# A recommendation tower with pairwise field products: gathers, folds and the splitting of two product chunks rearranged

### What does this kernel compute?

```python
e = jnp.stack([tbl_0[ids[:, 0]], ..., tbl_38[ids[:, 38]]], axis=1)      # 2048 x 39 x 16
def layer(x0, xk, W, b):
    out = jnp.einsum('bhd,bmd,shm->bsd', xk, x0, W) + b[None, :, None]
    return jax.nn.relu(out)
x1 = layer(e, e, W1, b1)         # W1: 128 x 39 x 39
x2 = layer(e, x1, W2, b2)        # W2: 128 x 128 x 39
z = jnp.concatenate([x1.sum(axis=-1), x2.sum(axis=-1)], axis=-1)
h = jnp.concatenate([z, dense_ctx], axis=1)
h = jnp.maximum(h @ W_top1 + b_top1, 0.0)
h = jnp.maximum(h @ W_top2 + b_top2, 0.0)
y = h @ W_top3
```

### Which lines change?

Chunks 2 and 3 are taken out of SPLIT: they are used whole in f32, and their high and low parts are no longer made. The next tile's gathers go over slabs 7 to 15 (24 tables) and slabs 0 to 5 of the tile after (15 tables), where all 39 went over slabs 3 to 15. The copy, turning and keeping of the fields move from the first quarter to the second (in the first tile as in the others), the product of the rest from slab 6 to slab 10, its split to slab 11. Chunk 0 of the quarter after next is multiplied in slab 2 of a quarter, where it was in slab 3. Folds stand later in a slab and take one step fewer, of which one is twice as wide. SyncE spreads quarter 0 of the next tile ahead of the loads of the rest.

```diff
@@ -28,7 +28,7 @@
 ONES, OTHERS = 2, 3
 CHUNKS = ONES * OTHERS
 CHUNK_SHIFTS = 3
-SPLIT = (2, 3, 4, 5)
+SPLIT = (4, 5)
 NS = len(SPLIT)
 SHIFTED = CHUNK_SHIFTS * FIELDS
 EXTRA = P - SHIFTED
@@ -65,44 +65,41 @@
 LANES = HALF // S2 + D_LANES
 MORE = 4 * S2
 FOLDED = LANES - MORE // S2 - 5
-FOLDS = QDIMS + 5
-FIELDS_AT = (0, 2, 4)
-TURN_AT = (0, 3, 2)
-KEEP_AT = (0, 3, 4)
-FIRST_FIELDS_AT = (1, 3, 4)
-FIRST_TURN_AT = (2, 0, 2)
-FIRST_KEEP_AT = (2, 0, 4)
-LATER_AT = (1, 4)
-SOONER_AT = (1, 4)
+FOLDS = QDIMS + 4
+FIELDS_AT = (1, 2, 4)
+TURN_AT = (1, 3, 2)
+KEEP_AT = (1, 3, 4)
+LATER_AT = (3, 4)
+SOONER_AT = (3, 4)
 USE_ORDER = [0, 1, 2, 3, CHUNKS, 4, 5]
-PAIRS_AT = {(3, 9): (2, 0), (0, 1): (1, 1), (0, 3): (1, 2), (0, 6): (1, 3), (1, 1): (1, 4), (1, 3): (1, 5)}
-USE_AT = {(0, 6): (1, 0), (1, 1): (1, 1), (1, 4): (1, 2), (1, 6): (1, 3), (1, 8): (1, CHUNKS),
+PAIRS_AT = {(2, 1): (2, 0), (0, 1): (1, 1), (0, 3): (1, 2), (0, 6): (1, 3), (1, 1): (1, 4), (1, 3): (1, 5)}
+USE_AT = {(3, 7): (2, 0), (0, 6): (1, 1), (1, 4): (1, 2), (1, 6): (1, 3), (1, 8): (1, CHUNKS),
           (2, 2): (1, 4), (2, 5): (1, 5)}
-HIGH_AT = {(0, 7): (1, 2), (1, 0): (1, 3), (1, 5): (1, 4), (1, 7): (1, 5)}
-LOW_AT = {(0, 9): (1, 2), (1, 1): (1, 3), (1, 6): (1, 4), (1, 9): (1, 5)}
-REST_AT = (1, 2, 1)
-REST_HIGH_AT = (1, 2, 5)
-REST_LOW_AT = (2, 1, 9)
-FIRST_REST_AT = (2, 2, 6)
-FIRST_REST_HIGH_AT = (2, 3, 0)
-FIRST_REST_LOW_AT = (2, 3, 3)
+HIGH_AT = {(1, 5): (1, 4), (1, 7): (1, 5)}
+LOW_AT = {(1, 6): (1, 4), (1, 9): (1, 5)}
+REST_AT = (2, 2, 9)
+REST_HIGH_AT = (2, 3, 4)
+REST_LOW_AT = (2, 3, 9)
+FIRST_REST_AT = (2, 3, 6)
+FIRST_REST_HIGH_AT = (3, 0, 0)
+FIRST_REST_LOW_AT = (3, 0, 3)
 HEAD_ORDER = [2, 3, 4, 5, 0, 1]
-FIRST_PAIRS_AT = {(0, 3): (1, 2), (0, 6): (1, 3), (0, 9): (1, 4), (1, 1): (1, 5), (1, 3): (1, 0), (1, 6): (1, 1)}
+FIRST_PAIRS_AT = {(0, 3): (1, 2), (0, 6): (1, 3), (0, 9): (1, 4), (1, 1): (1, 5), (1, 3): (1, 0), (1, 6): (1, 1),
+                  (3, 3): (2, 0)}
 FIRST_USE_AT = {(1, 2): (1, 2), (1, 4): (1, 3), (1, 6): (1, 4), (1, 8): (1, 5), (2, 0): (1, 0), (2, 2): (1, 1),
                 (2, 4): (1, CHUNKS)}
-FIRST_HIGH_AT = {(0, 5): (1, 2), (0, 8): (1, 3), (1, 2): (1, 4), (1, 5): (1, 5)}
-FIRST_LOW_AT = {(0, 9): (1, 2), (1, 1): (1, 3), (1, 3): (1, 4), (1, 6): (1, 5)}
+FIRST_HIGH_AT = {(1, 2): (1, 4), (1, 5): (1, 5)}
+FIRST_LOW_AT = {(1, 3): (1, 4), (1, 6): (1, 5)}
 X1_AT = (2, 7)
 SPLIT_AT = (2, 9)
-FOLD_AT = {(0, 3): [1], (1, 3): [2], (2, 3): [3], (2, 6): [4, 5], (2, 9): [6], (3, 1): [7],
-           (3, 3): [8], (3, 6): [0]}
+FOLD_AT = {(0, 6): [1], (1, 6): [2], (2, 3): [3], (2, 6): [4], (3, 1): [5], (3, 3): [6], (3, 6): [7, 0]}
 P1_AT = (0, 9)
-P2_AT = (1, 1, 9)
+P2_AT = (0, 3, 9)
 AHEAD = 3
@@ -116,12 +113,11 @@
-GATHER_SLAB = 3
-FIRST_TABLES = 13
-LAST_SLAB = 6
-FIRST_GATHER_SLAB = 7
+GATHER_SLAB = 7
+EARLY_SLABS = 6
+LATE_TABLES = 24
+FIRST_TABLES = 20
 BLOCK_FIELDS = P // DIM
-LAST_TABLES = FIELDS - FIRST_TABLES
 def chunk_at(places, first_places, here, first_quarter):
@@ -196,7 +192,7 @@
         rest_pairs = sb("rest_pairs", [P, QCOLS])
         rest_other = sb("rest_other", [P, QCOLS])
         pairs = sb("pairs", [P, CHUNKS, QCOLS])
-        pairs_high = sb("pairs_high", [P, NS, QCOLS], f32r)
+        pairs_high = sb("pairs_high", [P, BATCH // QCOLS, QCOLS], f32r)
         pairs_low = sb("pairs_low", [P, NS, QCOLS], f32r)
         w1_high = sb("w1_high", [P, NS, S1], f32r)
         w1_low = sb("w1_low", [P, NS, S1], f32r)
@@ -526,8 +522,8 @@
             copy_rest(0, 3, begun=True)
             wait_spread_read(0)
             write_fields(1)
+            spread_fields(1, 0)
             load_rest(1)
-            spread_fields(1, 0)
             spread_fields(1, 1)
             copy_rest(1, 0)
             copy_rest(1, 1)
@@ -544,10 +540,13 @@
                 else:
                     wait_spread_read(t)
                     write_fields(t + 1)
+                    spread_fields(t + 1, 0)
                     load_rest(t + 1)
-                    for q in range(QUARTERS - 1):
-                        spread_fields(t + 1, q)
-                        copy_rest(t + 1, q)
+                    spread_fields(t + 1, 1)
+                    copy_rest(t + 1, 0)
+                    copy_rest(t + 1, 1)
+                    spread_fields(t + 1, 2)
+                    copy_rest(t + 1, 2)
             with nc.Fori(1, TILES - 1, engines=[sp.engine], hint_back_edge=True) as t:
                 tile(t)
@@ -612,8 +611,7 @@
                 for q in range(QUARTERS):
                     for d in range(QDIMS):
                         i = QDIMS * q + d
-                        from_slab = FIRST_GATHER_SLAB if first else GATHER_SLAB
-                        if i == from_slab and not last:
+                        if i == GATHER_SLAB and not last:
                             pool.wait_ge(gathered, (t + 1) * (16 * FIELDS))
                             nc.gpsimd.tensor_copy(idx[:].unsqueeze(1), ids_all[:, bass.ds(t + 2, 1), :]).then_inc(idx_copied, 1)
@@ -626,14 +624,15 @@
                             add_more(t, q - 1, QDIMS - 1)
                         elif not first:
                             add_more(t - 1, QUARTERS - 1, QDIMS - 1)
-                        if first and i < LAST_SLAB:
-                            for f in range(FIRST_TABLES + LAST_TABLES * i // LAST_SLAB,
-                                           FIRST_TABLES + LAST_TABLES * (i + 1) // LAST_SLAB):
+                        if i < EARLY_SLABS and not last:
+                            begun = FIRST_TABLES if first else LATE_TABLES
+                            for f in range(begun + (FIELDS - begun) * i // EARLY_SLABS,
+                                           begun + (FIELDS - begun) * (i + 1) // EARLY_SLABS):
                                 gather(f, idx)
-                        if i >= from_slab and not last:
-                            j, late_slabs = i - from_slab, SLABS - from_slab
-                            for f in range(FIELDS * j // late_slabs, FIELDS * (j + 1) // late_slabs):
+                        if i >= GATHER_SLAB and not last:
+                            j, slabs = i - GATHER_SLAB, SLABS - GATHER_SLAB
+                            for f in range(LATE_TABLES * j // slabs, LATE_TABLES * (j + 1) // slabs):
                                 gather(f, idx)
             tile(0, first=True)
@@ -642,7 +641,7 @@
             tile(TILES - 1, last=True)
             add_more(TILES - 1, QUARTERS - 1, QDIMS - 1)
-            pool.wait_ge(gathered, TILES * 16 * FIELDS)
+            pool.wait_ge(gathered, (TILES - 1) * (16 * FIELDS) + LATE_TABLES * 16)
         @block.scalar
         def _(act):
@@ -795,7 +794,7 @@
                                 act.wait_ge(terms_added, t * (SLABS * D_TERMS))
                                 act.wait_ge(parts_scaled, t * (SLABS * NA))
                                 copy_act_fields(1)
-                            if (q, d, g) == (FIRST_FIELDS_AT if first else FIELDS_AT) and not last:
+                            if (q, d, g) == FIELDS_AT and not last:
                                 copy_fields(t + 1)
                             if (d, g) == LATER_AT and q == 2 and not last:
@@ -803,7 +802,7 @@
                                 act.wait_ge(terms_added, t * (SLABS * D_TERMS) + SLABS // 2 * D_TERMS)
                                 act.wait_ge(parts_scaled, t * (SLABS * NA) + SLABS // 2 * NA)
                                 copy_act_fields(0)
-                            if (q, d, g) == (FIRST_KEEP_AT if first else KEEP_AT) and not last:
+                            if (q, d, g) == KEEP_AT and not last:
                                 keep_fields_t(t + 1, second=first)
             tile(0, first=True)
@@ -945,10 +944,9 @@
                                             in1=lanes[:, d, MORE + FOLDED * S2:LANES * S2],
                                             op=ALU.add).then_inc(fold_step, 1)
                 elif step < FOLDS - 1:
-                    into, lane = [(0, 2), (1, 3), (0, 1), (0, 4)][step - QDIMS]
-                    nc.vector.tensor_tensor(out=folded[:, :, S2 * into:S2 * (into + 1)],
-                                            in0=folded[:, :, S2 * into:S2 * (into + 1)],
-                                            in1=folded[:, :, S2 * lane:S2 * (lane + 1)],
+                    n, lane = [(2, 2), (1, 1), (1, 4)][step - QDIMS]
+                    nc.vector.tensor_tensor(out=folded[:, :, 0:S2 * n], in0=folded[:, :, 0:S2 * n],
+                                            in1=folded[:, :, S2 * lane:S2 * (lane + n)],
                                             op=ALU.add).then_inc(fold_step, 1)
                 elif q == 0:
                     nc.vector.tensor_scalar(out=relu_sum[:], in0=folded[:, :, 0:S2], scalar1=0.0, scalar2=None,
@@ -1029,9 +1027,7 @@
                                     op=ALU.subtract).then_inc(w2_low_made, 1)
             make_pairs(0, 0, 2, nth=0)
             make_pairs(0, 0, 3, nth=0)
```

(4 more changed lines are left out.)

### What did one profiled run look like?

The page is one execution under the profiler, slowest core; times in us unless marked ns, Lnnn a source line. Parts: engine busy times, 40 slices in busy tenths (PEclk is TensorE's granted clock), DMA queues, the critical chain, the costliest instruction groups (busy, mean ns, idle before and its releaser), DMA issues.

```text
span 2286.7 us, 45285 instructions
## 1 busy us (share of the span) xinstructions
PE 2143.4 (94%) x9089; PEld 1681.7 (74%) x9089; DVE 1933.3 (85%) x5325; ACT 1903.9 (83%) x6628; POOL 1275.8 (56%) x1198
## 2 busy tenths in 40 slices
PE   0799999999999999999999999999999999998998
PEld 0577777777777777777777777777777777776775
DVE  1689799888888988988998898989889888987983
ACT  1688788888898888888888888988888888887894
POOL 7576465656746465664646556465656646564220
PEclk9999999999999999999999999999999999999999
DMA  3788888898988888898888989988888998888670
GB/s 98 162 154 186 185 172 184 171 186 174 188 189 168 184 168 186 176 188 190 169 183 171 187 169 188 193 168 186 176 184 167 185 193 175 181 176 175 129 145 1
DMA packets 173740, 389.43 MB, mean 170 GB/s; under 512 B 32305, under 2 KB 57953, under 8 KB 173361
## 3 DMA queue, kind: packets, MB, share of 16 engines
q0 software_dynamic: 94944, 273.94, 65.9%
q1 hardware_dynamic: 78160, 112.92, 17.0%
q10 hardware_dynamic: 434, 0.79, 0.1%
HBM read 99.03 MB, written 7.35 MB: 47 GB/s over the span
## 4 chain that ended last, share of the span: by engine, by line
PE 56%; DMA 17%; DVE 9%; issue 6%; SPq 6%; ACT 3%; POOL 2%; DVEq 1%; ACTq 0%; POOLq 0%
PE parts L1214 16%; PE parts L1216 14%; PE parts L1215 14%; DMA rest_other<-spread_from 6%; DMA lanes<-lanes 5%; DVE lanes L1069 5%; PE x_sum L1178 3%; DMA other<-spread_from 2%; PE x_sum L1173 2%; PE x_sum L1175 2%; PE x_sum L1174 2%; SPq L377 2%; DMA spread_from<-fields_t 2%; POOL rows L572 2%; DVE folded L949 2%
## 5 line engine op out<-in xcount | busy, mean ns | idle before, releaser
L1214 PE MATMUL parts<-w_high,x_high 128*128 128x512 f32 (+1 forms) x2560 | 1060.0, 414 | 67.7 <-DVE lanes L1069 60.8
L1069 DVE SCALAR_TENSOR_TENSOR lanes<-parts,act_fields,lanes 128x128 f32<-128x128 f32 x3328 | 952.7, 346 | 144.4 <-PE parts L1216 141.8
L779 ACT ACTIVATE scaled<-parts,act_fields 128x128 f32<-128x128 f32 x3072 | 875.4, 391 | 155.4 <-PE parts L1216 142.9
L1215 PE MATMUL parts<-w_low,x_high 128*128 128x512 f32 (+1 forms) x2560 | 989.6, 387 | 3.1 <-issue 3.1
L1216 PE MATMUL parts<-w_high,x_low 128*128 128x512 f32 (+1 forms) x2560 | 990.8, 387 | 0.0
L779 ACT ACTIVATE lanes<-parts,act_fields 128x128 f32<-128x128 f32 x3072 | 872.1, 406 | 122.2 <-PE parts L1216 114.9
L572 POOL DMA_INDIRECT rows<-tbl,idx x663 | 791.5, 1194 | 203.1 <-issue 199.5
L1214 PEld LDWEIGHTS parts<-w_high,x_high 128*128 128x128 f32 x2560 | 482.1, 188 | 249.2 <-DVE lanes L1069 125.7
L601 POOL DMA_DIRECT2D lanes<-scaled x256 | 244.0, 953 | 648.2 <-ACT scaled L779 582.1
L1215 PEld LDWEIGHTS parts<-w_low,x_high 128*128 128x128 f32 x2560 | 482.6, 189 | 113.3 <-issue 30.3
L1216 PEld LDWEIGHTS parts<-w_high,x_low 128*128 128x128 f32 x2560 | 481.9, 188 | 100.3 <-issue 3.3
(11 more groups left out here) (118 smaller groups left out, 842.9 us busy)
## 6 DMA issues: line engine op xcount, KB each, us to landing
lanes<-scaled POOLq DMA_DIRECT2D x256, 768.0 KB, 7.5
lanes<-lanes POOLq DMA_DIRECT2D x256, 256.0 KB, 7.0
other<-spread_from SPq DMA_DIRECT2D x189, 234.0 KB
one<-spread_from SPq DMA_DIRECT2D x128, 234.0 KB
rows<-tbl,idx POOLq DMA_INDIRECT x663, 2.3
rest<-rest_high SPq DMA_DIRECT2D x126, 64.0 KB, 7.9
other<-spread_from SPq DMA_DIRECT2D x63, 66.0 KB
rest<-rest_low SPq DMA_DIRECT2D x63, 64.0 KB, 8.4
```

The lines of the kernel that those rows point to most:

```text
L779: last_one = nc.scalar.activation(into, parts[:, g % BANKS, S2 * j:S2 * (j + 1)], ACT.Copy, scale=act_fields[:, m, i:i + 1])
L1069: nc.vector.scalar_tensor_tensor(out=into, in0=part, scalar=scale, in1=into if made else b2_rows[:], op0=ALU.mult, op1=ALU.add).then_inc(t ...
L1214: nc.tensor.matmul(into, high, w2_high[:, w], start=True, stop=False)
L1215: nc.tensor.matmul(into, high, w2_low[:, w], start=False, stop=False)
```

### How long did it take before?

| what | value |
|---|---|
| median of 3 runs | 2289.04 us (2285.45 to 2289.38) |
| profiled execution | 2288.72 us, span 2286.7 us |
| mean granted TensorE clock | 0.995 of full |
| busy: PE, DVE, ACT, POOL | 2143.4, 1933.3, 1903.9, 1275.8 us |
| splitting on ScalarE (L675) | 256 copies, 170.6 us, mean 666 ns |
| gathers (L572) | 663, mean 1194 ns on POOL, 2.3 us from issue to landing |
| chain that ended last | PE 56%, DMA 17%, DVE 9% |

### Did it help?

New time over old: 1.0558, so slower.

The changed kernel is slower: 2414.89 us (2413.69 to 2418.86, 4 runs) against 2288.51 us before (2285.45 to 2289.38, 4 runs), ratio 1.0558, interval [1.0539, 1.0576].

The account below looks back on a forecast made before the run. The prediction held that no single engine sets the pace, VectorE not alone. Its terms -55 - 30 + 22 + 30 = -33 us gave 2256 us, range 2212 to 2306 us, with chance 0.72 of faster.

Parts of the forecast that it names:

- The wait for the rest goes: VectorE's waits for the partners of the rest and ahead of folds, some 63 us over the span: most goes, -55 us.
- ScalarE waits some 6 us for the gathers and over half of it is hidden: ScalarE's copy of the fields in slab 6: waits about 6 us in each of 15 tiles, over half hidden, +30 us.
- -30 us for VectorE's relief: Chunks 2 and 3 unsplit: VectorE drops 128 of 256 subtractions, 88 us, of which a third is counted, -30 us.
- +22 us for TensorE: TensorE's whole chunks: 0.86 us in two pieces against three passes of 0.23 us, 0.17 us more, 128 times, +22 us.
- The prediction's own case for slower: Full 6 us gather wait reaches TensorE every tile (+90 us), saved VectorE time buys nothing: 2346 us; slower had chance 0.21.

### Why was the prediction wrong?

Predicted was 2256 us (2212 to 2306), faster; measured were 2414.89 us, slower by 5.6%. The main cause is that the change makes the next tile's data late at two places in every tile. VectorE waits 6.0 us for the partners of the rest and ScalarE 4.8 us for gathered rows; TensorE stands still 6.1 and 3.9 us behind them, and runs at half clock for some time after. With the product of the rest one slab later and the gathers finished one slab earlier, and all else as changed (below: the mended kernel), it took 2226.74 us: both together are worth 188 us, more than the whole loss of 126 us. Alone, the later product is worth 113 us and the earlier gathers 79 us.

- **The wait for the rest goes, since its product is placed later (the larger part of -55 us; the rest of it is the wait ahead of the folds): this is the step that failed.** The wait grew instead, from 24.4 to 65.5 us in 1,500 us; only the one ahead of the folds went, from 17.2 to 0.7 us. The step looked at the place of the product alone. The copying, turning and keeping of the fields, from which the partners come, moved by four slabs as well, and the loads of the rest moved behind eight spread loads of SyncE. From keeping the fields (slab 3, group 4) to the product (slab 6, group 1) there were 2.7 slabs before; after it is from slab 7, group 4 to slab 10, group 9, 3.5 slabs or 28 us at the 8.1 us of a slab without gaps (129.6 / 16). From the start of the fields' write to the landing of the last partner the data took 23.7 us on average before and 35.0 us after (38 us in the worst tile): the last partner was issued 19.6 us after that start, not 12.2, and landed 15.4 us after its issue, not 11.5. With the product one slab later, nothing else moved, the kernel took 2302.10 us; with the loads of the rest issued first again, and all else as changed, this wait was zero, but chunk 0 then waited 4.8 us a tile, and the time was 2357.28 us.
- The Trainium skill (DMA: Bandwidth & Descriptors, Queues, rings and completion order) says that on each DMA engine the descriptors of a ring are taken in ring order. The traces fit it, but do not show it alone: behind the spread loads the last partner landed 11.3 to 20.4 us after its issue in the 11 tiles of the changed kernel, ahead of them 10.8 to 12.1 us in the 12 of the kernel before. Why some tiles took 20 us and others 12 no run shows.
- **ScalarE waits some 6 us for the gathers and over half of it is hidden (+30 us).** The wait was seen rightly (4.8 us), its cost was mis-sized. 42.3 of 52.6 us, four fifths, came through to TensorE: five banks cover little when ScalarE stops taking any. With the last gathers over five slabs, not six, the kernel took 79 us less, against the 30 us of the sum, even though the wait for the rest grew by 0.8 us a tile.
- **The clock was left out of the sum.** Of the 143.4 - 129.6 = 13.8 us that a tile loses to both late arrivals, TensorE's gaps make 6.1 + 3.9 - 0.9 = 9.1 us (0.9 us a tile stay in the mended kernel); the other 4.7 us I put down to the stretches at half clock behind the gaps, where passes start 0.43 us apart instead of 0.23. In one tile these stretches were 5.1 us (1037.93 to 1043.0) and 5.9 us (1135.90 to 1141.8); at full clock half of that would have done, 5.5 us less. No run held the clock up with the gaps in place, so both figures are estimates.
- The Trainium skill (TensorE: Matmul & The Clock Gate, Wait — 56ns, not 53.3ns?) gives 426.7 ns cold (at 1.2 GHz) and 215.7 ns warm (at 2.4 GHz) between the starts of 512-column matmuls. The trace's 0.43 us at a granted clock of 0.50 agrees; the usual 0.23 us at 1.00 is a little longer.
- **Two chunks whole: -30 us for VectorE's relief, +22 us for TensorE.** In the kernel before with this alone, the time did not move (ratio 1.0000 [0.9984, 1.0017]). TensorE's gaps shrank by about 25 us over the span and its longer passes cost 22 us, so the net of -8 us was near and the two terms nearly cancel.
- **The prediction's own case for slower, 2346 us with the whole wait for the gathers let through (+90 us),** named one of the two right places but was too small: it still took the wait for the rest as saved.
- What the change could have given came near the sum: the mended kernel is 59 us under the kernel before with the whole chunks alone (2285.87 us), where the prediction had -55 us for the waits for the rest and the folds. Between these two kernels the two waits fell from 23.0 + 14.7 to 11.0 + 2.7 us in 1,500 us, about 36 us over the span; where the rest of the 59 us comes from no run shows, so the match is in part luck.
- The Trainium skill (Perfetto Trace Analysis, Identifying the Most-Contended Engine) warns that matmul busy time is no measure of how near TensorE is to its limit. The trace agrees: TensorE was busy for 2143.4 us in the page before and for 2134.8 us in the mended kernel, though its whole chunks add some 22 us of passes; a tile fell from 133.1 to 129.6 us all the same.

### What carries over to other kernels?

When work of a software pipeline is moved, measure the distance from the start of its data to its use, in slabs and in microseconds, and hold it against the time that the data took in the trace; the new place of the use says nothing by itself. A wait that the trace shows as an arrival behind the last issue of a queue moved here with the order of issues in that queue, and what was let pass became late in its place (chunk 0, 4.8 us a tile). A gap of the engine that sets the pace has to be priced with the slower clock behind it, here by the estimate 4.7 of the 13.8 us lost in a tile.

### What was not expected of the hardware?

In the changed kernel a gap of 3.83 us in TensorE's work was followed by passes 0.43 us apart for 5.9 us (1135.90 to 1141.8). With the loads of the rest issued first again, a gap of 2.65 us also came with a fall of the granted clock from 1.00 to 0.50. In the kernel before, with gaps of at most 1.6 us in the same 1,500 us, the clock there stayed at 1.00. At full clock a whole f32 chunk of 512 columns runs as two pieces of 0.43 us, 0.86 us in all, 3.7 times an f32r pass of 0.23 us.
